# Mamba decay exponents: the source term as the bias of four ScalarE exponentials, the gate's plus one on ScalarE

### What does this kernel compute?

```python
xBC = _silu(sum(xp[:, k:k + T, :] * conv_w[:, k] for k in range(D_CONV)) + conv_b)
acs = jnp.cumsum(a, -1)                       # a = dt * A, in each chunk and head
L = jnp.exp(_segsum(a))                       # exp(acs[l] - acs[s]) for s <= l, else 0
Yd = jnp.einsum('bcln,bcsn,bhcls,bcshp->bclhp', Cm, Bm, L, xdt)
# + the part of the carried state, + D_skip * xs, * silu(z), RMS norm, @ out_w
```

### Which lines change?

The mask rows of -1e30 move from `pickQ` to `pickA`, and `q` is no longer split into bf16 parts: it is the per-partition bias of the exponential, in four activations of 128x128, one for each head. `pickQ`, its matmul and the steps that built it are gone. The plus one of the gate becomes an Identity activation with a bias of one on ScalarE, after the square of its step.

```diff
@@ -1294,7 +1294,7 @@
         m.dtb, m.aneg = (S(n, [P, MEH]) for n in ("dtb", "aneg"))
         m.dsk, m.diagD = S("dsk", [P, ME * 2]), S("diagD", [P, ME * 2, P])
         m.tri, m.identb = S("tri", [P, P]), S("identb", [P, P], BF16)
-        m.pickA, m.pickQ = S("pickA", [P, MEH, P], BF16), S("pickQ", [P, ME, MH * P], BF16)
+        m.pickA = S("pickA", [P, MEH, P], BF16)
         m.rout = S("rout", [P, NT * ME])
         m.wst, m.ea, m.cd, m.q = (S(n, [P, NT * MEH]) for n in ("wst", "ea", "cd", "q"))
         m.rows = S("rows", [P, NT * P], BF16)
@@ -1351,21 +1351,17 @@
             do(G.tensor_copy(m.identb[:, :], k.ident[:, :]))
 
             do(G.memset(m.pickA[:, :, :], 0.0))
-            do(G.memset(m.pickQ[:, :, :], 0.0))
+            do(G.affine_select(out=m.pickA[QUADS:, :, :], in_=m.pickA[QUADS:, :, :], compare_op=ALU.is_ge, fill=-1e30,
+                               base=3, pattern=[[0, MEH], [-1, P]], channel_multiplier=4))
+            do(G.memset(parts[:, :, 3 * MEH:QUADS], 0.0))
             do(G.memset(parts[:, :, QUADS:], 1.0))
             do(G.affine_select(out=parts[:, :, QUADS:], in_=parts[:, :, QUADS:], compare_op=ALU.is_ge, fill=0.0, base=0,
                                pattern=[[0, NT], [-4, P - QUADS]], channel_multiplier=1))
             do(G.affine_select(out=parts[:, :, QUADS:], in_=parts[:, :, QUADS:], compare_op=ALU.is_ge, fill=0.0, base=3,
                                pattern=[[0, NT], [4, P - QUADS]], channel_multiplier=-1))
-            do(G.affine_select(out=m.pickQ[:, :, :].rearrange("p e (h l) -> p (e h) l", h=MH),
-                               in_=m.pickQ[:, :, :].rearrange("p e (h l) -> p (e h) l", h=MH), compare_op=ALU.is_ge,
-                               fill=-1e30, base=4 * QUADS, pattern=[[0, MEH], [1, P]], channel_multiplier=-4))
             for part in range(3):
                 do(G.affine_select(out=m.pickA[:, :, :], in_=m.pickA[:, :, :], compare_op=ALU.not_equal, fill=1.0,
                                    base=-MEH * part, pattern=[[-1, MEH], [0, P]], channel_multiplier=1))
-                pq = m.pickQ[:, :, :].rearrange("p e (h l) -> p e h l", h=MH)
-                do(G.affine_select(out=pq, in_=pq, compare_op=ALU.not_equal, fill=1.0, base=-MEH * (3 + part),
-                                   pattern=[[-MH, ME], [-1, MH], [0, P]], channel_multiplier=1))
 
         @block.vector
         def _(dve):
@@ -1413,12 +1409,11 @@
                 first = t[:, :].rearrange("p (b c n) -> p b c n", b=BATCH, n=MEH)[:, :, 0, :]
                 do(V.memset(first, 0.0))
 
-            for src, first in ((acs, 0), (q, 3)):
-                for part in range(3):
-                    out = parts[:, :, (first + part) * MEH:(first + part + 1) * MEH]
-                    do(V.tensor_copy(out, by_head(src)))
-                    if part < 2:
-                        do(V.tensor_tensor(by_head(src), by_head(src), out, ALU.subtract))
+            for part in range(3):
+                out = parts[:, :, part * MEH:(part + 1) * MEH]
+                do(V.tensor_copy(out, by_head(acs)))
+                if part < 2:
+                    do(V.tensor_tensor(by_head(acs), by_head(acs), out, ALU.subtract))
             dve.sem_inc(parts_ready.sem, 1)
 
             do(V.tensor_scalar(m.cw[:, :, :], m.cw[:, :, :], 0.5, None, ALU.mult))
@@ -1433,7 +1428,7 @@
             for n in range(ME * 2):
                 do(V.tensor_scalar(m.diagD[:, n, :], k.ident[:, :], m.dsk[:, n:n + 1], None, ALU.mult))
             k.scalar_steps = do.n
-            dve.wait_ge(consts.sem, consts.at(14))
+            dve.wait_ge(consts.sem, consts.at(11))
 
         @block.scalar
         def _(act):
@@ -1463,7 +1458,7 @@
             pe.wait_ge(a_ready.sem, a_ready.at(1))
             nc.tensor.matmul(ps_acs, m.tri[:, :], v[:, :], start=True, stop=True)
             nc.tensor.matmul(ps_tot, k.ones[:, :], v[:, :], start=True, stop=True).then_inc(summed.sem, 1)
-            pe.wait_ge(consts.sem, consts.at(7))
+            pe.wait_ge(consts.sem, consts.at(8))
             pe.wait_ge(parts_ready.sem, parts_ready.at(1))
             with pe.Fori(0, NG // 2) as i:
                 for r in range(2):
@@ -1479,7 +1474,7 @@
     rows_turned.close(NG)
     rows_copied.close(NG)
     own.close(k.scalar_steps)
-    consts.close(14)
+    consts.close(11)
     to_act.close(4)
     acted.close(8)
     a_ready.close(1)
@@ -1581,10 +1576,9 @@
                 inc(ins, b["x_turned"])
                 wait(pe, b["L"], u)
                 rows = m.rows[:, tile * P:(tile + 1) * P]
-                nc.tensor.matmul(bankL, rows, m.pickQ[:, e, :], start=True, stop=False, skip_group_check=True)
                 for h in range(MH):
                     ins = nc.tensor.matmul(bankL[:, h * P:(h + 1) * P], m.pickA[:, e * MH + h, :], rows,
-                                           start=False, stop=(h == MH - 1), skip_group_check=True)
+                                           start=True, stop=True)
                 inc(ins, b["exponent"])
 
             def mix_unit(u):
@@ -1656,19 +1650,27 @@
                 wait(act, a["silu"], n)
                 inc(A.activation(th[:, :], cv[:, n % 2, :], ACT.Tanh), a["tanh"])
 
+            def twice_sigmoid(n):
+                wait(act, a["tanh"], n + 1)
+                inc(A.activation(th[:, :], th[:, :], ACT.Identity, bias=k.ones[:, 0:1]), a["sigmoid"])
+
             def z_unit(u):
                 wait(act, b["z"], u + 1)
                 wait(act, b["y2"], u - 7)
                 inc(A.activation(sz[:, u % 8, :], bankZ[:, 0:ZW], ACT.Tanh, scale=0.5), b["z_tanh"])
 
             def open_unit(u):
-                r = u % 2
+                _, e, _, tile = unit(u)
+                c, r = tile * MEH + e * MH, u % 2
                 wait(act, b["x_turned"], u + 1)
                 wait(act, b["y"], u - 1)
                 inc(A.copy(XB[:, r, :], bankX[:, 0:ZW + P]), b["XB"])
                 wait(act, b["exponent"], u + 1)
                 wait(act, b["M"], u - 1)
-                inc(A.activation(L[:, r, :], bankL, ACT.Exp), b["L"])
+                for h in range(MH):
+                    hl = slice(h * P, (h + 1) * P)
+                    ins = A.activation(L[:, r, hl], bankL[:, hl], ACT.Exp, bias=m.q[:, c + h:c + h + 1])
+                inc(ins, b["L"])
 
             def square(u):
                 wait(act, b["y2"], u + 1)
@@ -1696,6 +1698,8 @@
                     tanh_piece(piece_of(t, 2))
                 if ok(t - 1):
                     square(t - 1)
+                if piece_of(t, 2) is not None:
+                    twice_sigmoid(piece_of(t, 2))
 
         @block.vector
         def _(dve):
@@ -1712,10 +1716,6 @@
                 out = cv[:, n % 2, back:SEQ]
                 inc(V.scalar_tensor_tensor(out, piece[:, 0:SEQ - back], m.cw[:, c, i:i + 1], out, ALU.mult, ALU.add),
                     tap_done if i < 2 else a["conv"])
-
-            def twice_sigmoid(n):
-                wait(dve, a["tanh"], n + 1)
-                inc(V.tensor_scalar(th[:, :], th[:, :], 1.0, None, ALU.add), a["sigmoid"])
 
             def gate(u):
                 wait(dve, b["z_tanh"], u + 1)
@@ -1784,8 +1784,6 @@
                     add(t - CLOSE)
                 if piece_of(t, 1) is not None:
                     tap(piece_of(t, 1), 1)
-                if piece_of(t, 2) is not None:
-                    twice_sigmoid(piece_of(t, 2))
 
         @block.gpsimd
         def _(pool):
```

### What does the profiler show before the change?

The page is one execution under the profiler, slowest core; times in us unless marked ns, Lnnn a source line. Parts: engine busy times, 40 slices in busy tenths (PEclk is TensorE's granted clock), DMA queues, the critical chain, the costliest instruction groups (busy, mean ns, idle before and its releaser), DMA issues. The chain is left out here.

```text
span 2209.1 us, 37228 instructions
## 1 busy us (share of the span) xinstructions
PE 1715.5 (78%) x11038; PEld 1422.8 (64%) x11039; DVE 1371.9 (62%) x3057; ACT 844.4 (38%) x1859; POOL 1072.1 (49%) x1178
## 2 busy tenths in 40 slices
PE   6889643799999999999797996277774888367773
PEld 4479631588888888888664885266663556266672
DVE  4534474799999999998563445733433556823435
ACT  2222122465555565555322221244432443244331
POOL 2136451477777777777413363355552001355552
PEclk9989855899999999999899897588986787588887
DMA  6001210000000000000040015011112002111114
GB/s 205 1 27 41 69 37 0 1 1 1 1 1 1 1 1 1 1 1 1 29 139 18 23 41 158 20 39 38 38 38 91 1 1 84 41 38 39 38 38 131
DMA packets 60858, 81.58 MB, mean 37 GB/s; under 512 B 24720, under 2 KB 30896, under 8 KB 60720
## 3 DMA queue, kind: packets, MB, share of 16 engines
q1 hardware_dynamic: 46640, 51.01, 7.4%
q0 software_dynamic: 14080, 28.86, 4.5%
HBM read 54.93 MB, written 24.90 MB: 36 GB/s over the span
## 5 line engine op out<-in xcount | busy, mean ns | idle before, releaser
L820 POOL DMA_INDIRECT y_rows<-y,slot_row x220 | 221.6, 1007 | 278.6 <-DVE y L951 130.9
L860 PE MATMUL ps<-w,inner_slot 128*128 x1760 | 267.7, 299 | 82.5 <-DVE y L951 51.8
L848 PE MATMUL ps<-gT,w_slot 128*128 128x128 f32 x1760 | 262.8, 297 | 50.5 <-ACT gT L882 40.7
L860 PEld LDWEIGHTS ps<-w,inner_slot 128*128 128x128 f32 x1760 | 237.7, 210 | 98.7 <-issue 97.6
L848 PEld LDWEIGHTS ps<-gT,w_slot 128*128 128x128 f32 x1760 | 239.3, 211 | 63.6 <-issue 51.1
L928 DVE TENSOR_TENSOR hb<-ps,b 128x512 f32<-128x512 f32 x142 | 98.2, 691 | 267.8 <-PE ps L848 132.5
L1713 DVE SCALAR_TENSOR_TENSOR cv<-ps,cw,cv 128x1021 f32<-128x1021 f32 (+2 forms) x192 | 245.0, 1276 | 17.3 <-ACT cv L1651 14.8
L814 POOL DMA_INDIRECT rows_in<-xn_rows,slot_token x188 | 189.7, 1009 | 69.1 <-issue 49.7
L1820 POOL TENSOR_TENSOR y<-t,sz 128x256 f32<-128x256 f32 x128 | 94.7, 740 | 183.6 <-DVE t L1757 183.6
L1558 PE MATMUL ps<-xnT,win 128*128 128x512 f32 x256 | 132.0, 641 | 31.0 <-DVE cv L1713 26.5
L1607 PE MATMUL ps<-XB,M 128*128 128x64 f32 x1024 | 142.5, 262 | 0.0
(11 more groups left out here) (282 smaller groups left out, 4191.5 us busy)
## 6 DMA issues: line engine op xcount, KB each, us to landing
w<-in_L_ffn_W SPq DMA_DIRECT2D x6, 2048.0 KB, 11.0
back<-y_rows SPq DMA_DIRECT2D x48, 256.0 KB, 5.8
xn_rows<-xn SPq DMA_DIRECT2D x32, 256.0 KB, 3.7
rows_in<-xn_rows,slot_token POOLq DMA_INDIRECT x220
y_rows<-y,slot_row POOLq DMA_INDIRECT x220
out_x<-x SPq DMA_DIRECT2D x8, 256.0 KB, 3.0
win<-in_L_attn_in_w SPq DMA_DIRECT2D x1, 1544.0 KB, 10.4
b<-in_L_ffn_b SPq DMA_DIRECT2D x2, 512.0 KB, 10.8
```

What stands on the lines that cost most here:

```text
L820: nc.gpsimd.indirect_dma_start(kept, bass.IndirectOffsetOnAxis(ap=k.slot_row[:, s:s + 1], axis=0), k.y[:, s % RING, :], None).then_inc(sto ...
L848: ins = nc.tensor.matmul(h1[:, u, b * P:(b + 1) * P], w[:, b * P:(b + 1) * P], k.gT[:, r, :], start=True, stop=True)
L860: ins = nc.tensor.matmul(py[:, q % 2, :], k.inner_slot[:, q % RING, b * P:(b + 1) * P], w_dn[:, ds(e * (FB * D) + b * D, D)], start=(b == ...
```

### What were the times without the change?

| what | value |
|---|---|
| median of 3 runs (lowest, highest) | 2214.8 us (2211.37, 2219.22) |
| the profiled execution: own time, span | 2210.86 us, 2209.1 us |
| whole span, busy: PE, DVE, ACT, POOL | 78%, 62%, 38%, 49% |
| 700 to 800 us (units), busy: PE, DVE, ACT, POOL | 98.78, 96.53, 58.38, 72.13 us of 100; granted clock 1.00 |
| 440 to 1020 us: L1584, pickQ matmul (PE) | 109 times, 379 ns each |
| 440 to 1020 us: L1671, Exp of 128x512 (ACT) | 109 times, 609 ns each |
| 440 to 1020 us: L1718, plus one of 128x1024 (DVE) | 55 times, 1172 ns each |
| 440 to 1020 us: L1657, tanh of 128x1024 (ACT) | 55 times, 1057 ns each |

### What did the forecast say?

The prediction took a loop through all engines, closed by the single `th`, to bound the units: likeliest +0.7 us per pair over about 62 pairs, +43 us; scalars -9 us; from 2214.8 to 2249 us, 8 in 10 between 2216 and 2276.

### Faster or slower?

The edit cost 2.5% of the run time.

The changed kernel takes 2273.59 us (median of 9 runs) where the kernel before takes 2215.15 us (median of 10): ratio 1.0251, 95% interval 1.0225 to 1.0276, so by the ratio about 56 us slower (the two medians lie 58 us apart). Forecast were 2249 us, from 2216 to 2276.

The account below looks back on a forecast made before the run.

Parts of the forecast that it names:

- the loop: In the units stage, a chain through all engines repeating every 10.6 us per pair sets the time; +0.6 to 0.95 us per pair.
- the other side: Units stage bound by how full TensorE is: 0.76 us per pair saved, about -47 us, with scalars 2159 us; faster 0.13.
- the wrong branch: In the units, GpSimd's product frees the single `th`, for which the next tanh has waited 2.00 us, closing the chain.
- The plus one on ScalarE: Between tanh and first tap: about 1.06 us added per pair, half hidden by 0.54 us of waiting, +0.45 to 0.5 us.
- The four exponentials: In the units, one Exp of 0.62 us becomes four at 0.263 us, 1.05 us or less: +0.1 to 0.45 us per pair.
- The other four exponentials: The pair's other Exp, also split, falls into the wait before the tanh; no time added.
- The scalars: Stage before the units: five VectorE steps on `q` go (2.8 us), some four drop from 2.4 to 0.7 us; some -9 us.

### Why the forecast had the direction right, one term too small and the path half right

The main cause of the loss is work added to the loop that sets the pace of the units. In the steady state the same chain repeats for every two units with one convolution piece (a pair): VectorE's sum into `x` releases TensorE's list, which ends in the projection of the next piece; the projection releases the first tap on ScalarE; behind it ScalarE runs the z gate, the copy XB and the exponentials in order; they release VectorE's `M`, and M, a tap and the sums lead to the next sum into `x`. Beside TensorE's list runs a branch through GpSimd: its product frees the single tile `th`, and the tanh and the square follow on ScalarE ahead of the first tap. The change put the plus one into this branch, which became the longer one (+0.40 us), and made the exponentials longer (+0.54 us); in every second pair M became longer as well (+0.17 us). A pair went from 10.65 to 11.61 us. Over the units stage that made 59.1 us, of which the shorter scalars gave 8.1 us back; the kernel became 2.5% slower.

- **Full engines do not bound this stage; the loop does.** The forecast said so against a busy table of 98.78 us of TensorE and 96.53 us of VectorE in 100, and this held. The change took one operation of 1.17 us per pair from VectorE and two matmuls of 0.38 us from TensorE; both became idle (80.76 and 87.99 us of 100) at an unchanged clock of 1.00, and the pairs became longer. With the plus one alone moved to ScalarE, all else as before, the kernel was 1.36% slower (0.93 to 1.79%) though VectorE had less to do. The forecast's price for the other side, 0.76 us per pair from TensorE, was too high in any case: the next matmul starts 0.21 us after the one that went, so that the two make some 0.42 us.
- **Where the loop closes: the forecast took the wrong branch for the kernel before.** It closed the loop through the single `th`, because the tanh had waited 2.00 us for GpSimd. But the first tap behind that tanh then waited another 0.54 us for TensorE's projection, so the branch through `th` had time to spare and the one through TensorE's list set the pace: 4.97 us from the sum into `x` to the first tap. With the plus one on ScalarE the branch through `th` took 5.36 us and became the one that binds. With two tiles for the tanh in the changed kernel a pair went from 11.61 to 11.15 us and the first tap was back at 4.96 us; with the plus one moved one step later it came at 4.97 us. The forecast's price came out near all the same, because it took the 0.54 us off the plus one, and that is most of the slack between the two branches. No run doubled the tile in the kernel before; that this would gain nothing there follows from the slack and was not measured.
- **The plus one on ScalarE, forecast +0.45 to 0.5 us per pair, measured +0.40.** The forecast took 0.54 us of waiting from 1.06 us, which is 0.52 us. But ScalarE started each of these activations some 0.1 us before the row of the one ahead ended (tanh from 704.90 us for 1.06 us, square at 705.87 us), so the plus one of 1.13 us takes 1.04 us of the branch, and the slack is 0.64 us and not 0.54 us. With the plus one alone moved, the pairs in which M was not lengthened were 0.37 us longer. With the same activation placed one step later, behind the exponentials, a pair took 11.15 us instead of 11.61 us. It is the place in ScalarE's order that costs, not the work.
- **The four exponentials, forecast +0.1 to 0.45 us, in the likeliest sum of 0.7 us some 0.2 to 0.25 us, measured +0.54.** This is the term that was mis-sized. It was priced by a 128x128 copy of 263 ns without a bias operand, partly overlapped. One Exp of 128x128 with a per-partition bias took 381 ns, without the bias 295 ns; four of them 1.16 us and 0.79 us, where the one Exp of 128x512 took 0.62 us. So 0.18 us of the term are the split and 0.36 us the bias, by a run of the kernel before with four exponentials without bias (10.81 us per pair, 0.56% slower) and one of the changed kernel with the bias, and so the source token's part of the exponents, left out (11.17 us per pair). The Trainium skill, on the page "ScalarE: Activation LUTs" in the section "What ACT_TABLE_LOAD costs", adds about 93 ns for each pointer operand of an activation; the 86 ns between 381 and 295 agree. The other four exponentials of a pair fell into idle time, as forecast: ScalarE waited 0.49 us for TensorE after them.
- **A collision that the forecast did not have: +0.17 us in every second pair.** M's place against GpSimd's list shifted: in every second pair it started 0.30 us after Xw and took 0.86 us instead of 0.69 us; before, it had started 0.44 us after Xw there and taken 0.72 us. With the plus one put back on VectorE it met `carried` in every second pair and took 1.11 us, which is why that kernel's pairs stayed at 11.36 us instead of 11.16 us. The Trainium skill, on the page "SBUF — State Buffer" in the section "Who interferes with whom", says that a VectorE instruction with two SBUF inputs contends with a GpSimd instruction that reads SBUF; M has two (`L` and `past`), and the longer M agree. Which of the two starts first decides who pays: without the bias, with two tanh tiles and with the plus one a step later, M started 0.07 to 0.08 us ahead of Xw in every second pair and kept 0.69 us, and Xw took 1.08 to 1.10 us instead of 0.61 us, which did not lengthen the pair. A shift by a few tenths of a microsecond against GpSimd's list thus cost or gave back 0.1 to 0.2 us per pair.
- **The scalars, forecast -9 us, measured -8.1 us.** VectorE's five steps on `q` (2.8 us) went, and four steps that had taken 2.1 to 2.4 us beside GpSimd's list took 0.43 to 0.69 us once that list was done earlier (-6.7 us); two other steps met the list instead (+1.6 us).

The forecast total, 0.7 us per pair and +34 us, is thus short of the measured 0.96 us and about +56 us by the bias and the collision, less the 0.05 to 0.1 us by which the plus one was priced too high. The time still fell into the forecast range, 2.4 us under its upper end. That was close: the 0.96 us lie just outside the 0.6 to 0.95 us to which the terms had been added up.

### What carries over to other kernels?

In a software pipeline with engines at 97 to 99%, follow the chain from one release back to the same release before shifting work, with every branch that runs beside it. The branch that binds is the one whose sum is the period. A long wait on a branch does not show that it binds: here the tanh waited 2.00 us for GpSimd, and the first tap behind it on the same engine still had to wait for TensorE. An operation costs by the place that it takes in an engine's order, and an engine with 40% of its time idle can be the wrong place for it. If work is moved there, try it behind the last instruction that others wait for: here the same plus one cost 0.46 us per pair less one step later, 0.37 us of it in the loop and the rest through M, which then started ahead of GpSimd. Price a split activation with its operands: four of 128x128 with a bias took nearly twice the time of one of 128x512.

### What did the hardware show that was not expected?

Activations of 128x128 in a row start about 0.17 us apart without a bias operand ((0.80 - 0.295) / 3) and 0.26 us apart with one ((1.16 - 0.381) / 3), so that the bias was paid on every one of them and not hidden by the one before. VectorE's M, 0.69 us alone, took 1.11 us when it was issued 0.05 us behind the start of a GpSimd product of 0.61 us, and the GpSimd product behind it took 1.06 us; issued 0.07 us ahead of such a product, M took its 0.69 us and the product 1.10 us.
